# Four graph layers on one core: VectorE adds edge counts straight from PSUM instead of from ScalarE's 16-bit copies

**Profiler page.** The page is one execution under the profiler, slowest core; times in us unless marked ns, Lnnn a source line. Parts: engine busy times, 40 slices in busy tenths (PEclk is TensorE's granted clock), DMA queues, the critical chain, the costliest instruction groups (busy, mean ns, idle before and its releaser), DMA issues.

```text
span 1794.8 us, 24077 instructions
## 1 busy us (share of the span) xinstructions
PE 1477.4 (82%) x7623; PEld 800.6 (45%) x7623; DVE 1332.4 (74%) x2090; ACT 729.0 (41%) x1595; POOL 524.5 (29%) x490
## 2 busy tenths in 40 slices
PE   2788995049788886579999999959899989999997
PEld 2365444023533332445555555835444434444443
DVE  8796996995599999659899999779277547723223
ACT  1285664037455553535454555432144324412000
POOL 1788888830000110155565656000000000002000
PEclk9998997569799999779999999969999999999999
DMA  4101001135111210255565667101011212120000
GB/s 150 25 6 8 7 6 28 44 107 148 39 56 43 71 43 0 67 164 176 168 180 174 180 181 173 17 0 47 0 47 47 70 47 70 48 92 1 6 23 29
DMA packets 67730, 125.22 MB, mean 70 GB/s; under 512 B 12649, under 2 KB 31195, under 8 KB 67546
## 3 DMA queue, kind: packets, MB, share of 16 engines
q0 software_dynamic: 22944, 58.12, 12.9%
q1 hardware_dynamic: 29524, 55.55, 9.3%
q10 hardware_dynamic: 15206, 10.85, 2.0%
HBM read 109.07 MB, written 15.22 MB: 69 GB/s over the span
## 4 chain that ended last, share of the span: by engine, by line
PE 48%; DVE 17%; POOL 14%; issue 11%; ACT 4%; DMA 3%; DVEq 2%; another core or an unknown queue 0%; ACTq 0%; SPq 0%; POOLq 0%
PE PS L1148 17%; POOL recs L641 14%; PE PS L1034 6%; DVE arena L1786 6%; PE PS L1116 5%; PE PS L1196 5%; PE PS L1020 4%; DVE arena L1782 3%; PE PS L1184 2%; ACT arena L1467 2%; PE PS L1192 2%; DVE arena L1922 1%; PE PS L910 1%; PE PS L915 1%; PE PS L1084 1%
## 5 line engine op out<-in xcount | busy, mean ns | idle before, releaser
L1148 PE MATMUL PS<-arena 128*125 128x512 f32 x720 | 313.7, 599 | 12.4 <-ACT arena L1526 6.6
L641 POOL DMA_INDIRECT recs<-arena x170 | 273.4, 1608 | 94.6 <-issue 94.3
L1467 ACT ACTIVATE arena<-arena,gslot 128x32 f32<-128x32 f32 x832 | 184.9, 308 | 183.4 <-DVE arena L1905 103.4
L1034 PE MATMUL PS<-arena 128*32 128x128 f32 (+1 forms) x3328 | 231.9, 310 | 23.2 <-issue 10.7
L688 POOL DMA_INDIRECT arena<-xup,gidx x208 | 197.8, 951 | 145.5 <-DVE arena L1914 70.9
L1034 PEld LDWEIGHTS PS<-arena 128*32 128x32 f32 x3328 | 175.4, 110 | 131.0 <-issue 79.5
L969 PE MATMUL PS<-arena 125*128 125x512 f32 (+1 forms) x480 | 190.2, 534 | 44.4 <-DVE arena L1786 44.4
L1148 PEld LDWEIGHTS PS<-arena 128*125 128x125 f32 x720 | 136.6, 190 | 189.0 <-issue 189.0
L1914 DVE TENSOR_TENSOR arena<-PS,arena 128x768 f32<-128x768 f32 x208 | 197.2, 948 | 0.0
L695 POOL CAST arena<-cnt_s 125x1250 f32<-125x1250 uint16 x10 | 12.6, 1306 | 498.5 <-PE PS L1148 498.5
L969 PEld LDWEIGHTS PS<-arena 125*128 125x128 f32 x480 | 85.9, 191 | 148.7 <-issue 77.9
(11 more groups left out here) (304 smaller groups left out, 1960.1 us busy)
## 6 DMA issues: line engine op xcount, KB each, us to landing
arena<-in_spline_wT SPq DMA_DIRECT2D x16, 1024.0 KB, 5.4
arena<-uv_rows SPq DMA_DIRECT2D x14, 610.4 KB
arena<-h_rows SPq DMA_DIRECT2D x26, 256.0 KB
h_rows<-arena ACTq DMA_DIRECT2D x24, 256.0 KB, 2.3
arena<-as_rows SPq DMA_DIRECT2D x8, 610.4 KB
arena<-xup,gidx POOLq DMA_INDIRECT x208
recs<-arena POOLq DMA_INDIRECT x170
xup<-arena SPq DMA_DIRECT2D x10, 250.0 KB
```

Of the source, the lines that this page charges most:

```text
L641: pool.indirect_dma_start(out=recs, out_offset=bass.IndirectOffsetOnAxis(pos[:, c:c + 1], 0), in_=rec[:, c, :], in_offset=None).then_inc(s ...
L1034: ins = t.matmul(PS[quad * DB:(quad + 1) * DB, bank, o0 * MUL:o0 * MUL + w], sel4[:, s, v * DB:(v + 1) * DB], prod[:, s, c0 * MUL:c1 * MUL ...
L1148: ins = t.matmul(PS[:NP, b, :], basis[:, slot, (k * HB + b) * NP:(k * HB + b + 1) * NP], w_sp[:, slot, k * D:(k + 1) * D], start=(first an ...
L1467: ins = A(sel4[:, s, y * DB:(y + 1) * DB], eq4[:, m // 4, s * DB:(s + 1) * DB], ACT.Copy, scale=gslot[:, par, c + R_Y + y:c + R_Y + y + 1])
```

**Timings so far.**

| what | value |
|---|---|
| device time, median of 3 | 1796.46 us (1792.71 to 1797.09) |
| time of the profiled execution | 1796.63 us |
| its span | 1794.8 us |
| PE, DVE, ACT, POOL busy in the span | 82%, 74%, 41%, 29% |
| count loop, first and last copy L1297 | 155.5 to 279.8 us |
| first of the maxima L1751 | 312.00 us |
| first MLP product L904 | 382.65 us |
| PE L936 / L941 / L947 on the chain of waits begin | 452.91 / 455.49 / 462.83 us |
| DVE L1782, first work of the heads | 470.17 us |

**Reference program.**

```
edge_index = jnp.stack([src, dst])
x = _layernorm(x + _L0_gnn_ref(x, edge_index, ...), axis=-1)                               # attention, 8 heads
x = _layernorm(x + _L1_gnn_ref(x, edge_attr_4, edge_attr_8, edge_index, ...), axis=-1)     # MLP on edges, messages
x = _layernorm(x + _L2_gnn_ref(x, ..., edge_index), axis=-1)                               # attention, splines
x = _layernorm(x + _L3_gnn_ref(x, ..., edge_index), axis=-1)                               # mean of neighbours
```

**Modification.** ScalarE's copy of each block of counts is gone, and so are its 16-bit buffer and its semaphore. VectorE's addition reads the f32 block in PSUM, and TensorE waits for that addition before it writes to the banks again.

```diff
-        cnt_ev = at(28300, [NP, 3, HALF], u16)
...
-        s_cnt_left = sem("s_cnt_left")
...
             def count_pair(n):
...
                 if n >= 3:
-                    pe.wait_ge(s_cnt_left, n - 2)
+                    pe.wait_ge(s_cnt_flushed, n - 2)
...
-            def counts_out(n):
-                act.wait_ge(s_cnt_ps, n + 1)
-                if n >= 3:
-                    act.wait_ge(s_cnt_flushed, n - 2)
-                psv = PS[:NP, 2 * (n % 3):2 * (n % 3) + 2, :].rearrange("p a n -> p (a n)")[:, 0:HALF]
-                A(cnt_ev[:, n % 3, :], psv, ACT.Copy).then_inc(s_cnt_left, 1)
...
             for n in range(NPAIR):
-                counts_out(n)
...
             def flush_counts(n, word):
-                dve.wait_ge(s_cnt_left, n + 1)
+                dve.wait_ge(s_cnt_ps, n + 1)
                 if n >= 1:
                     dve.wait_ge(s_cnt_flushed, n)
                 k = ((word >> (5 * (n % WP))) & 31).with_bounds(min_val=0, max_val=NBK - 1)
                 dstv = cnt_d[:, bass.ds(k * HALF, HALF)]
-                v.tensor_tensor(dstv, cnt_ev[:, n % 3, :], dstv, ALU.add).then_inc(s_cnt_flushed, 1)
+                psv = PS[:NP, 2 * (n % 3):2 * (n % 3) + 2, :].rearrange("p a n -> p (a n)")[:, 0:HALF]
+                v.tensor_tensor(dstv, psv, dstv, ALU.add).then_inc(s_cnt_flushed, 1)
```

**Predicted.** VectorE bounds the count loop: +33.6 us of additions less some 5 us of wait, about 28 us, mostly absorbed before the heads. With the MLP about 12 us earlier, heads start about 4 us earlier: 1792.5 us, range 1785 to 1801.

**Outcome.** The edit hardly moved the run time (+0.39%).

| what | before | after |
|---|---|---|
| device time, median of 30 runs each | 1795.31 us | 1801.27 us |
| ratio of the times | | 1.0039, 95% interval 1.0028 to 1.0050 |
| profiled execution | 1796.63 us | 1806.40 us |
| its span | 1794.8 us | 1804.5 us |

The ratio stands for about +7 us; the medians differ by 6.0. The profiled execution of the changed kernel lies in the upper part of its runs (1795.41 to 1808.24), so its trace shows somewhat more than the typical loss.

What follows compares the result with a forecast made beforehand.

Steps and rivals of the forecast that it cites:

- ScalarE's copies return nothing: Count loop: ScalarE's 70.1 us of copies lie beside VectorE's work, and removing them gains nothing by itself.
- The price of the addition: Count loop: VectorE's f32 addition out of PSUM takes 800 ns against 477, 104 times, +33.6 us.
- The slack: Between maxima and heads: the softmax terms could come about 33 us later without holding TensorE's transposes.
- The MLP comes forward: Edge MLP before the heads: some 17 scatters at the loop's faster rate, 0.7 us saved each, start it about 12 us earlier.
- the count loop ends about 28 us later, and the maxima with it: Count loop and maxima: +33.6 us of VectorE additions less some 5 us of wait.
- The wait given back: Count loop: VectorE gets back some 5 us of its 6.7 us wait for ScalarE's copies.
- The route to the other side that I named: Addition over 0.9 us or TensorE stalling the loop; maxima 40 us or more late, about 1804 us; slower by over 0.3%: 0.16.

**Why the prediction was wrong.**

The main cause of the outcome: the addition from PSUM takes 797 ns where the 16-bit addition took 477, VectorE fills the count loop, and so the loop grew by 36.0 us. The maxima behind it began 40.7 us later in the profiled execution. They had 31.9 us of slack before the heads, time in which VectorE and then TensorE's transposes had waited for other work. The remaining 8.8 us came through there, about 7 in the ratio of 1.0039.

- **ScalarE's copies return nothing.** I forecast this, and it held: with the copies put back beside the addition from PSUM, waited for by VectorE and read by nobody, the kernel was still 1.0041 (1.0022 to 1.0059) times as long as before the change.
- **The price of the addition.** Estimated at 800 ns from other f32 operations out of PSUM in the same trace, measured 797. With GpSimd's scatters kept out of the loop, the additions alone lengthened it by 30.0 us (126.3 to 156.3).
- **The slack.** I put it at about 33 us, from VectorE's 24.1 us of waiting for the MLP and from TensorE's weight products behind that. Measured 31.9.
- **The MLP comes forward.** I expected about 12 us by faster scatters in a longer loop; it was 35.3 (380.9 to 345.6 us). The direction was right, the size far off. I had let the scatters keep their rate of the old loop, but beside additions from PSUM their mean fell from 1394 to 1230 ns, 106 fitted into the loop for 74, and they were over before the maxima. It bought nothing: VectorE's chain was the later one.
- **The step that failed: "the count loop ends about 28 us later, and the maxima with it".** The maxima came 40.7 us later. It was the price of the loop and of what lies between loop and maxima that was too low, in three terms. The wait given back was 2.4 us and not 5: VectorE's idle time ahead of the additions fell from 7.2 to 4.8 us, and 3.9 of these are now a wait for TensorE's first counts, at the start of the loop. The one-hots, which the change does not touch, rose from 393 to 415 ns, 5.0 us in all, since GpSimd's scatters hold them up: without scatters in the loop they took 383 ns. I had put both this and the next term at nothing. And the first row of the maxima's input took 13.4 us to come where it took 8.3, because the scatters, now finished earlier, let the 1.7 MB of records be loaded in the same moment. By the same account 28 us would have let the heads begin about 4 us early (an estimate, 31.9 - 28); each us beyond 32 came through.
- **The route to the other side that I named**, with a chance of 0.16 for a loss of over 0.3%, had the right form and nearly the right size, maxima 40 us late or more and about 1804 us. But I hung it on an addition above 0.9 us or on TensorE's new wait stalling the loop. The addition took 797 ns, and the trace shows no such stall, so the match is luck.
- **The collision of the two loads** is shown for the profiled execution only. With the record load held back until the row had landed the wait was 8.1 us and the ratio 1.0018 (1.0001 to 1.0035). But with ScalarE's copies put back and the load left alone the wait was 8.0 us too, at a ratio of 1.0041, and the intervals overlap. How much of the median's 7 us it makes stays open.

My first theory of the whole had two parts: two chains of which the later one starts the heads, and a loop whose length is the sum of VectorE's own durations. The second part failed in one experiment. With every second addition from PSUM I expected a loop of 146 us and a gain of 0.7 to 0.9%. The loop took 160.3 us, and the time was level with before (1.0003, 0.9981 to 1.0025). VectorE and GpSimd had fallen into step, one pair of edge tiles for each scatter of 1.48 us; with the scatters held out of it the same loop took 140.8 us.

The Trainium skill, in "SBUF — State Buffer", section "SBUF: two separate sides", says that VectorE and GpSimd share a pair of SBUF ports by an exclusive lock. A VectorE operation in a two-port mode takes it, or, against a GpSimd operation that reads SBUF, one with two SBUF inputs; or GpSimd's operation takes it. Whichever starts first holds it for the whole instruction. The traces agree with this in direction: scatters had a mean of 1564 ns with an f32 addition of two SBUF inputs added to each pair, 1394 beside 16-bit additions with two SBUF inputs, and 1230 beside additions with one. With half of the additions from PSUM, where GpSimd had the pace, one-hots rose to 475 ns, from 387 without scatters. No run here looks at the ports themselves, and the port as the cause is not shown.

**What to carry to other kernels.**

Price a change on an engine off the critical path as its shift less the slack, and then list what lies on the way of the shift. Here maxima that began 31 us later (half of the additions from PSUM) left the time level, and 41 us did not. Where GpSimd issues indirect DMAs beside VectorE's 16-bit operations, don't add up durations from a trace of before: which of the two waits depends on the mix, and a cheaper mix can give nearly the same loop (half of the additions from PSUM: 160.3 us, all of them: 164.1). A transfer that becomes ready earlier may meet another that is on the critical chain.

**What the runs showed of the hardware that was not expected.**

- Two engines in step: a VectorE loop of 104 pairs took GpSimd's period, 106 scatters of 1.18 + 0.30 us, though with the scatters held out of it the loop took 140.8 us and not 160.3.
- GpSimd's scatters go with where VectorE's additions read. Mean of a scatter in the loop: 1394 ns beside 16-bit additions in SBUF, 1564 with an f32 addition in SBUF added to them (in the slowest of ten executions), 1230 beside f32 additions out of PSUM.
- An addition of 164 f32 constants per pair, 315 ns each and 32.8 us in all, lengthened the loop by only 21.1 us. Three things took up the rest. The one-hots and the 16-bit additions were 2.3 us cheaper (one-hots 382 ns, as without scatters: GpSimd gave way there). VectorE's idle time ahead of its additions fell from 7.2 to 4.9 us. And neighbouring VectorE operations overlap in the trace: the busy times of the loop's three groups of VectorE operations before add up to 139.8 us where VectorE was busy for 120.8, and those of the four groups with the added operation to 170.2 where it was busy for 144.3. In the profiled execution the loss came back through the scatters' end, 17.5 us later at the records' first transpose.
